# Joining the first loads of an attention and expert kernel: x, context and key weights in one transfer

## The edit

x moves from a transfer of its own into the front transfer, ahead of the context and the key weights (320 KB in all, where x had 128 KB and front 256 KB). The query weights leave it and become the second transfer (64 KB). The statistics of x now wait for front, the query strips for the query weights' own semaphore. In VectorE's program the split of the biases moves from ahead of the statistics to behind them. Two filler matmuls of 256 columns are added.

```diff
-WARM_UP, BRIDGE = 8, 4
+WARM_UP, BRIDGE = 8, 6
...
-FRONT, FRONT_N = columns(ctx=S, w_k=D, w_q=D)
+FRONT, FRONT_N = columns(x=TT * D, ctx=S, w_k=D)
...
-        x_in = sb("x_in", [P, TT, D])
...
-        bias_in = sb("bias_in", [BIAS_ROWS, P])
-        ctx_t, wk_t, wq_t = front_sb[:, FRONT["ctx"]], front_sb[:, FRONT["w_k"]], front_sb[:, FRONT["w_q"]]
+        bias_in, wq_in = sb("bias_in", [BIAS_ROWS, P]), sb("wq_in", [P, D])
+        x_in = front_sb[:, FRONT["x"]].rearrange("p (t d) -> p t d", t=TT)
+        ctx_t, wk_t, wq_t = front_sb[:, FRONT["ctx"]], front_sb[:, FRONT["w_k"]], wq_in[:]
...
         def _(sp):
-            sp.dma_start(x_in[:].rearrange("p t d -> p (t d)"), x).then_inc(x_loaded, 16)
             sp.dma_start(front_sb[:], front).then_inc(front_loaded, 16)
+            sp.dma_start(wq_in[:], w_q).then_inc(wq_loaded, 16)
             sp.dma_start(mid_sb[:], middle).then_inc(mid_loaded, 16)
...
             def lay_wq(pair):
-                act.wait_ge(front_loaded, 16)
+                act.wait_ge(wq_loaded, 16)
...
             def stats_x():
-                dve.wait_ge(x_loaded, 16)
+                dve.wait_ge(front_loaded, 16)
...
             find_rows()
+            stats_x()
             split_bias()
-            stats_x()
             lay_wk(0)
             norm(0)
             norm(1)
```

More of the change, by code:

```diff
@@ L111, with build @@
 BIAS_ROWS = 4 * GROUPS
-FRONT, FRONT_N = columns(ctx=S, w_k=D, w_q=D)
+FRONT, FRONT_N = columns(x=TT * D, ctx=S, w_k=D)
 MIDDLE, MIDDLE_N = columns(b_v=1, mask=TT * S, w_v=D, b_o=D, w_o=D, router=E, b_e=E)
-def build(nc, x, bias, front, middle, w_gate_up, w_down, out):
+def build(nc, bias, front, w_q, middle, w_gate_up, w_down, out):
     f32, f32r, bf16 = mybir.dt.float32, mybir.dt.float32r, mybir.dt.bfloat16
@@ L207, in build @@
         ps_down = [(bank[:, 0:D], bank[:, D:2 * D]) for bank in (ps_o, ps_c)]
-        x_loaded, bias_loaded, front_loaded, mid_loaded = sem("x_loaded"), sem("bias_loaded"), sem("front_loaded"), sem("mid_loaded")
+        bias_loaded, wq_loaded, front_loaded, mid_loaded = sem("bias_loaded"), sem("wq_loaded"), sem("front_loaded"), sem("mid_loaded")
         gate_up_loaded, down_loaded = sems("gate_up_loaded", 2), sem("down_loaded")
@@ L311, in _ @@
             pool.wait_ge(mid_loaded, 16)
-            nc.gpsimd.tensor_tensor(x_bias[:], x_in[:], b_o.unsqueeze(1).to_broadcast([P, TT, D]), ALU.add)\
+            nc.gpsimd.tensor_tensor(x_bias[:], x_in, b_o.unsqueeze(1).to_broadcast([P, TT, D]), ALU.add)\
                 .then_inc(x_bias_ready, 1)
@@ L1184 @@
         joined = {
-            "front": [a["ctx_1024"][b].T,
-                      a["xattn_w_k"].T, a["xattn_w_q"].T],
+            "front": [tokens(a["x"][b]), a["ctx_1024"][b].T, a["xattn_w_k"].T],
             "middle": [a["xattn_b_v"][:, None], tokens(a["mask_Bx1xSxS2_ff0"][b, 0]), a["xattn_w_v"].T,
@@ L1189 @@
         }
-        joined["x"] = [tokens(a["x"][b])]
+        joined["w_q"] = [a["xattn_w_q"].T]
         joined["bias"] = [_np.repeat(_np.concatenate([strips(a["xattn_b_q"]), strips(a["xattn_b_k"])]), 2, 0)]
@@ L1195 @@
     nc = _bacc.Bacc("TRN2", target_bir_lowering=False, num_devices=B)
-    order = ["x", "bias", "front", "middle", "w_gate_up", "w_down"]
+    order = ["bias", "front", "w_q", "middle", "w_gate_up", "w_down"]
     args = [nc.dram_tensor(n, maps[0][n].shape, _mybir.dt.from_np(maps[0][n].dtype), kind="ExternalInput").ap() for n in order]
```

## The program it belongs to

```python
def _layernorm(x, axis=-1, eps=1e-05):
    m = jnp.mean(x, axis=axis, keepdims=True)
    v = jnp.var(x, axis=axis, keepdims=True)
    return (x - m) / jnp.sqrt(v + eps)

# x, ctx_1024: (8, 256, 128) f32; 16 heads of 8; mask (8, 1, 256, 256)
def _L0_xattn_ref(q, k, v, mask, w_q, b_q, w_k, b_k, w_v, b_v, w_o, b_o):
    qh, kh, vh = split(q @ w_q.T + b_q), split(k @ w_k.T + b_k), split(v @ w_v.T + b_v)
    scores = jnp.einsum('bhtd,bhsd->bhts', qh, kh) * scale + mask
    attn = jax.nn.softmax(scores, axis=-1)
    out = jnp.einsum('bhts,bhsd->bhtd', attn, vh)      # heads joined again
    return out @ w_o.T + b_o

x = x + xattn(_layernorm(x), ctx_1024, ctx_1024, mask, ...)
# 16 routed experts of 64 features, 4 used per token, and one shared MLP of 128
x = x + ffn(_layernorm(x), ...)
return x
```

## The kernel as it stood

| what | value |
|---|---|
| time, median of 2 | 48.99 us (48.93 to 49.05) |
| the profiled execution's own time | 48.9 us |
| span of its slowest core (core 2) | 47.0 us |
| spans of the eight cores | 45.8 to 47.0 us, median of each die 46.4 us |
| granted TensorE clock | 1.000 (core 5: 0.996) |
| busy: PE, DVE, ACT, POOL | 42.1, 32.5, 31.7, 24.3 us |
| PE in 2 to 4 us, 4 to 6 us, 6 to 8 us | 2.00, 1.28, 1.75 us busy |
| filler matmuls (12), from 0.88 us | 4.40 us busy |
| chain that ended last | PE 61%, ACT 12%, DMA 10% (all of it the front transfer), DVE 8% |

### Its profile

The page is one execution under the profiler, slowest core; times in us unless marked ns, Lnnn a source line. Parts: engine busy times, 40 slices in busy tenths (PEclk is TensorE's granted clock), DMA queues, the critical chain, the costliest instruction groups (busy, mean ns, idle before and its releaser), DMA issues.

```text
span 47.0 us, 1173 instructions; the slowest of 8 cores (45.8 to 47.0 us)
## 1 busy us (share of the span) xinstructions
PE 42.1 (90%) x389; PEld 33.3 (71%) x389; DVE 32.5 (69%) x169; ACT 31.7 (67%) x75; POOL 24.3 (52%) x38
## 2 busy tenths in 40 slices
PE   2999469999999999999989999999989999999900
PEld 1334169979967777878668899885959888899700
DVE  1466062779999999989744434878998999995020
ACT  0920083888999979899889999993918568465000
POOL 3942305005999997999999790046256000750000
DMA  0498999997000000000000000000000000000101
GB/s 0 115 147 201 335 263 275 289 335 275 20 0 7 0 0 14 0 0 0 0 0 0 14 0 0 0 7 0 0 0 0 14 0 0 0 0 0 56 0 56
DMA packets 1189, 2.84 MB, mean 61 GB/s; under 512 B 144, under 2 KB 544, under 8 KB 1184
## 3 DMA queue, kind: packets, MB, share of 16 engines
q1 hardware_dynamic: 1152, 2.77, 21.1%
q10 hardware_dynamic: 32, 0.01, 0.1%
HBM read 2.65 MB, written 0.13 MB: 59 GB/s over the span
## 4 chain that ended last, share of the span: by engine, by line
PE 61%; ACT 12%; DMA 10%; DVE 8%; issue 2%; SPq 1%; DVEq 0%
PE ps_e L442 14%; DMA front_sb<-front 10%; PE ps_o L463 7%; PE ps_s L423 5%; PE ps_e L372 5%; ACT prob L692 4%; PE ps_c L563 4%; PE ps_e L545 4%; PE ps_o L563 4%; PE ps_s L524 2%; ACT L741 2%; PE ps_s L528 2%; PE ps_c L397 2%; PE ps_s L525 2%; DVE hid L1013 2%
## 5 line engine op out<-in xcount | busy, mean ns | idle before, releaser
L301 POOL TENSOR_TENSOR sco<-sco,mx 128x512 f32<-128x512 f32 x11 | 11.3, 1042 | 1.0 <-DVE mx L894 0.9
L894 DVE CUSTOM_DVE_ANT_0 sco<-ps_s,mid_sb 128x256 f32<-128x256 f32 x32 | 11.5, 420 | 0.1
L442 PE MATMUL ps_e<-ident,sco 128*128 128x128 f32 x64 | 9.4, 280 | 0.3 <-ACT prob L692 0.2
L322 POOL TENSOR_TENSOR gate_up_low<-gate_up_t,gate_up_high 128x512 fp32r<-128x512 f32 (+1 forms) x5 | 5.8, 1166 | 5.2 <-ACT gate_up_high L716 5.2
L442 PEld LDWEIGHTS ps_e<-ident,sco 128*128 128x128 f32 x64 | 6.8, 141 | 1.9 <-issue 1.3
L692 ACT ACTIVATE prob<-ps_e 128x512 f32<-128x512 f32 x11 | 6.3, 596 | 0.5 <-PE ps_e L442 0.3
L330 POOL TENSOR_TENSOR hid_w<-hid,e_w 128x256 f32<-128x256 f32 x4 | 2.7, 674 | 5.6 <-DVE e_w L993 4.2
L363 PE MATMUL ps_s<-zeros 128*128 128x512 bf16 (+1 forms) x12 | 4.4, 557 | 0.9 <-POOL zeros L277 0.9
L728 ACT ACTIVATE g_act<-ps_s,rstd 128x256 f32<-128x256 f32 (+1 forms) x10 | 4.5, 454 | 1.0 <-PE ps_s L528 1.0
L463 PE MATMUL ps_o<-prob,v_ext 128*32 128x128 f32 x128 | 4.8, 276 | 0.1
L682 ACT ACTIVATE sco<-sco,mx 128x256 f32<-128x256 f32 x10 | 4.4, 503 | 0.3 <-DVE mx L894 0.3
(11 more groups left out here) (136 smaller groups left out, 88.7 us busy)
## 6 DMA issues: line engine op xcount, KB each, us to landing
gate_up_t<-w_gate_up SPq DMA_DIRECT2D x1, 768.0 KB, 8.4
down_t<-w_down SPq DMA_DIRECT2D x1, 576.0 KB, 9.5
mid_sb<-middle SPq DMA_DIRECT2D x1, 464.5 KB, 5.9
gate_up_t<-w_gate_up SPq DMA_DIRECT2D x1, 384.0 KB, 6.7
front_sb<-front SPq DMA_DIRECT2D x1, 256.0 KB, 4.7
x_in<-x SPq DMA_DIRECT2D x1, 128.0 KB, 2.2
out<-y_sb SPq DMA_DIRECT2D x2, 64.0 KB, 1.6
bias_in<-bias ACTq DMA_DIRECT2D x1, 8.0 KB, 2.0
```

Of the source, the lines that this page charges most:

```text
L301: nc.gpsimd.tensor_tensor(sco[:, u, at], sco[:, u, at], mx[:, u, at].unsqueeze(2).to_broadcast([P, len(heads), S]), ALU.subtract).then_inc ...
L322: nc.gpsimd.tensor_tensor(gate_up_low[:, cols], gate_up_t[:, cols], gate_up_high[:, cols].bitcast(f32), ALU.subtract).then_inc(weights_low, 1)
L442: last = nc.tensor.transpose(ps_e[u % 2][:, at:at + P], sco[:, u, n, k * P:(k + 1) * P], ident[:])
L894: nc.vector.tensor_tensor_reduce(out=sco[:, u, n, :], in0=ps_s[u % PER_QUAD][:, n * S:(n + 1) * S], in1=mask_sb[:, t, :], scale=-1.0, scal ...
```

## Expected

TensorE's wait for the key strips, behind front's landing, was taken to bound the start: landing 4.0 to 4.9 plus about 1.9 us gave 5.9 to 6.8 against 6.25, so the time hardly moves: 48.9 us, range 48.2 to 49.8.

## Timing with the edit

Slower: a run takes 0.75% more time than it did.

| | before | changed |
|---|---|---|
| median | 48.88 us (22 runs) | 49.24 us (23 runs) |
| ratio to before, 95% interval | | 1.0075 (1.0048 to 1.0101) |
| mean span of a core (before: from the 13 executions timed beside the first experiments) | 46.4 us | 46.8 us |
| mean span of the slowest core, same executions | 46.9 us | 47.2 us |
| mean landing of front, all eight cores of the profiled executions | 4.99 us | 4.09 us |

A forecast was written before the change was run, and what follows sets the result against it.

The forecast's parts named there:

- The stretch behind the landing: From front's landing to the first key projection: 0.9 + 0.64 + 0.35, about 1.9 us, where it was 0.35.
- The landing: Arrival of the joined 320 KB transfer, issued at 0.73 us: 3.3 to 4.2 us from issue, at 4.0 to 4.9.
- early cores: Cores where front had landed by 4.17 us before: landing maybe at 3.6, a loss of about 0.4 us.
- The first key projection: TensorE's start on the key strips, at landing + about 1.9 us: 5.9 to 6.8 us.
- The added fillers: Two more filler matmuls, some 0.4 us, hold TensorE to about 5.7 us on early cores, where it was free at 5.3.
- The late cores: Cores with a late front landing, said to set the time: gain up to 0.4 us or lose up to 0.5.
- The sum of the prediction: Start of the first key projection as landing 4.0 to 4.9 us plus about 1.9: 5.9 to 6.8 us.
- A shift of TensorE's start: After the first key projection TensorE is nearly gapless, so a shift of this start passes to the end almost whole.
- The other side: Joined transfer lands at 5.4 us, start at 7.3, 1.05 us later: 50.0 us; slower by over 2% had chance 0.13.

The follow-up runs named there:

- the first experiments: The earliest follow-up runs; the first listed put four fillers in place of six in the changed kernel: one comparable execution, 49.25 us.
- two more traces with the same start: Changed kernel with four fillers in place of six (49.25 us); changed kernel without ScalarE's wait for the first gate and up weights (49.27 us).

## Looking back

### Why the prediction was wrong

The forecast was 48.9 us, a hair faster than before, in a range of 48.2 to 49.8. The time, 49.24 us (ratio 1.0075, interval 1.0048 to 1.0101), lies in the range, but on the other side of before and clear of noise.

**The main cause.** Joining x to the transfer of the context and the key weights (front) makes the statistics of x wait for all of it. With the bias split and the key strips they put 1.82 us between the landing and TensorE's first key projection, where it had been 0.35 on the slowest core. The landing came only 0.9 us earlier (mean of eight cores 4.99 to 4.09), so the first key projection starts 0.42 us later (5.51 to 5.93); the query projection starts 0.15 us later on six cores of the trace, 0.3 us later in two more traces with the same start. With the same transfers, fillers and operations, but the statistics taken over a constant tile that is there early, the ratio to before went from 1.0075 to 0.9987 (0.9926 to 1.0049). That ratio leaves out three executions a little above 49.3 us; with them the mean time is 0.1 us above before instead of 0.38. The mean span of a core is back whole: 46.43 us, against 46.46 before and 46.78 in the changed kernel.

**Point by point.**

- *The stretch behind the landing would be 1.9 us.* It was 1.82 us. Right.
- *The landing would be at 4.0 to 4.9 us, on early cores at 3.6.* It was at 3.5 to 4.6 over the eight cores. Right, a little better than said. But most of it isn't due to joining: taking the query weights out, with x still apart, already brought the context and the key weights to 4.3 to 4.4 us on the mean core (4.99 before), and the joined transfer to 4.1.
- *The first key projection would start at 5.9 to 6.8 us.* 5.3 to 6.4. Right to better.
- *The added fillers would hold early cores to 5.7 us.* True of one core alone (5.55 us); on the others TensorE was idle for 0.2 to 0.9 us before the key projection, so the strips held them. Six fillers alone in the kernel before gave a ratio of 1.0015 (0.9966 to 1.0065).
- *The late cores, which set the time, would gain up to 0.4 us or lose up to 0.5, the early ones would lose 0.4, and so the time would hardly move.* This is the step that failed. The last landing went from 5.90 to 4.56 us, 1.34 us earlier, and the stretch behind it grew by 1.47, so that the latest key projection went from 6.25 to 6.39: the late cores had no gain to set against the loss of the early ones. The sum of the prediction said the same: the middle of its 5.9 to 6.8 us (6.35) was already behind the 6.25 of before, and was read as no change. The slowest and the fastest core did come closer together (46.4 to 47.1 us on the six cores, 45.8 to 47.0 before), but by the early ones getting slower, which was written off as harmless. Landings change from execution to execution, and the slowest core is now one, now another, so "late core" is not a fixed core: the time is the latest of eight draws, and when the draws move by 0.3 us on average (mean span 46.4 to 46.8), so does the latest (46.9 to 47.2).
- *A shift of TensorE's start passes to the end almost whole.* It does, span = start of the query projection + 39.3 us, but there is a second path that was not looked for: the landing of the first gate and up weights + 36.5 us. In the changed kernel it held two of eight cores, for 0.4 us each. It also explains why giving x its own transfer back as a fourth small transfer did not help (ratio 1.0104): it put that landing to 11.2 us on two cores. With that wait taken away the same kernel came to 0.9998 (0.9958 to 1.0038), level with before.
- *The other side, 50.0 us, by a landing at 5.4.* No core of the traced execution landed later than 4.6; the slower time came another way.

What stays open: how the 0.36 us divide between the later start and the landing of the gate and up weights over many executions. On the six cores of the one trace it is 0.15 and 0.14 us. Against the second as the main part stands the changed kernel without the wait for these weights: it gave a single comparable time, 49.27 us, with the mean core at 46.8 us as in the changed kernel. Open too is how far the slowest core, and not the mean one, would recover with the statistics off the path.

The Trainium skill ("DMA: Bandwidth & Descriptors", Rules for kernel authors) says to coalesce many small transfers into a large one, and also to issue early, compute, and wait late. The traces agree with both, and here they pull against each other: at the same 320 KB the joined transfer brought the last byte 0.2 to 0.3 us sooner than two transfers did, and it took away the 1.5 us of VectorE's work (bias split and statistics) that had run under the transfer.

### What to carry to other kernels

Join transfers only if no long work could start on a part of them: a first part that feeds a serial chain (here statistics, rstd, normalisation) can be worth its own small transfer, and the earlier landing of the joined one must be set against all the work that moves behind it. When a change also takes data out of the transfer that is waited for, count that gain apart, as it can be had without joining. When a term of a sum is a landing that varies from core to core and run to run, forecast the shift of the whole spread, not of the one latest core of one trace; and before easing one wait, look for the next one in the queue, as an added transfer also delays everything issued behind it.

### What the runs showed of the hardware

- A larger transfer can land sooner when it stands first in the queue: from its issue front took 2.6 to 4.7 us (mean 3.8) for 256 KB as the second transfer and 2.7 to 3.8 us (mean 3.3) for 320 KB as the first. The 8 KB bias block, issued by ScalarE at the same moment in both, went from 2.0 to 2.8 us to 2.3 to 3.6 us.
- A late start can cost TensorE clock as well. On core 4 of the kernel with the old transfers and the new order of work it was idle for 1.97 us and got a granted clock of 0.50 (1.2 GHz) from 9 us on, into the window from 11 to 13 us; its span was 50.1 us where core 5, idle for 1.69 us and with the clock whole, had 48.2. One core in one trace does not show that the idle time was the reason.
- The granted clock does not show everything. On core 3 of the changed kernel it reads 1.00 throughout (2.4 GHz), yet two matmuls of the key projection take 1.22 us and a transpose 0.42, where core 5 has 0.70 and 0.27; the core ends at 48.8 us. The idle time of 0.63 us before them is not the reason by itself: core 5 had been idle for 0.88 us, and core 3's last ten fillers had already taken 3.19 us, core 5's 2.76. What keeps a core slow stays open.

```profile
6.39 1.22 PE L372 MATMUL ps_e<-front_sb,wk_strips 128*128 128x256 f32 x2 [0.63 <-DVE wk_strips L840]
...
7.61 0.42 PE L381 MATMUL ps_s<-ident,xn 128*128 128x128 f32 x1
```
